# The issue orders of all five engines of a two-layer vision tower, laid out anew

**Profile.** The page is one execution under the profiler, slowest core; times in us unless marked ns, Lnnn a source line. Parts: engine busy times, 40 slices in busy tenths (PEclk is TensorE's granted clock), DMA queues, the critical chain, the costliest instruction groups (busy, mean ns, idle before and its releaser), DMA issues.

```text
span 474.7 us, 7990 instructions; the slowest of 8 cores (466.3 to 474.7 us)
## 1 busy us (share of the span) xinstructions
PE 436.6 (92%) x2912; PEld 191.9 (40%) x2912; DVE 348.8 (73%) x768; ACT 275.7 (58%) x547; POOL 148.6 (31%) x147
## 2 busy tenths in 40 slices
...
DMA packets 17849, 21.90 MB, mean 46 GB/s; under 512 B 7347, under 2 KB 15195, under 8 KB 17170
## 3 DMA queue, kind: packets, MB, share of 16 engines
...
q0 software_dynamic: 432, 1.18, 1.0%
...
...
## 4 chain that ended last, share of the span: by engine, by line
PE 61%; DVE 23%; DMA 6%; issue 4%; ACT 2%; POOL 2%; SPq 2%; DVEq 0%; ACTq 0%; POOLq 0%
PE banks L650 11%; PE banks L669 10%; PE banks L621 9%; DVE attn_mxp L761 9%; PE banks L1039 5%; PE banks L989 4%; DMA attn_ks<-attn_stack 3%; PE banks L253 3%; PE banks L1497 2%; DMA tok_x<-tok_x_dram 2%; PE banks L690 2%; ACT attn_probs L554 1%; SPq L488 1%; PE banks L1517 1%; PE banks L1384 1%
## 5 line engine op out<-in xcount | busy, mean ns | idle before, releaser
L761 DVE TENSOR_REDUCE attn_mxp<-banks 128x1 f32<-128x512 f32 (+3 forms) x320 | 177.0, 600 | 17.6 <-PE banks L621 10.5
L554 ACT ACTIVATE attn_probs<-banks 128x512 f32<-128x512 f32 (+3 forms) x320 | 150.6, 546 | 56.3 <-PE banks L650 22.0
L621 PE MATMUL banks<-attn_ks,attn_qs 99*128 99x512 bf16 (+4 forms) x320 | 105.4, 359 | 10.9 <-DVE attn_mxp L761 4.6
L669 PE MATMUL banks<-attn_qs,attn_ks 99*128 99x512 bf16 (+4 forms) x320 | 98.4, 351 | 1.8 <-ACT attn_probs L554 1.3
L650 PE MATMUL banks<-attn_probs,attn_v 128*32 128x512 f32 (+3 forms) x640 | 73.9, 550 | 0.2
L968 ACT ACTIVATE moe_hs<-banks,moe_b 128x512 f32<-128x512 f32 x64 | 43.2, 687 | 33.3 <-PE banks L1039 21.6
L621 PEld LDWEIGHTS banks<-attn_ks,attn_qs 128*128 128x128 bf16 (+1 forms) x320 | 31.0, 99 | 67.5 <-DVE attn_mxp L761 42.5
L72 POOL TENSOR_TENSOR norm_stat<-norm_stat,norm_mhalf 128x4 f32<-128x4 f32 x16 | 16.7, 1047 | 129.2 <-DVE norm_stat L66 129.0
L669 PEld LDWEIGHTS banks<-attn_qs,attn_ks 128*128 128x128 bf16 (+1 forms) x320 | 30.1, 98 | 50.3 <-ACT attn_probs L554 34.3
L1039 PE MATMUL banks<-norm_xt,moe_w1p 128*128 128x512 bf16 x192 | 49.1, 380 | 0.0
L922 POOL TENSOR_TENSOR moe_yt<-moe_yt,moe_yw 128x512 f32<-128x512 f32 x28 | 36.1, 1289 | 26.7 <-DVE moe_yw L1138 25.7
...
## 6 DMA issues: line engine op xcount, KB each, us to landing
...
tok_x<-tok_x_dram SPq DMA_DIRECT2D x2, 1024.0 KB, 14.3
...
```

The source lines that it names most:

```text
L554: act_e.activation(probs[:, GH * slot + j, 0:w], scores_t[:, n % SCORES, 0:w], ACT.Exp, scale=SCALE).then_inc(exp_done, 1)
L621: r = pe.matmul(out[:, 0:w], qs[b][0:K, qt // QT, hh // PACK, P * (qt % QT):P * (qt % QT) + P], ks[b][0:K, kh, hh, 0:w], start=True, stop= ...
L669: r = pe.matmul(into, ks[b][0:K, kt // 4, h0 + j, P * (kt % 4):P * (kt % 4) + P], qs[b][0:K, qh, (h0 + j) // PACK, q0 - 512 * qh:512], sta ...
L761: dve.tensor_reduce(mxp[:, k % 4, j, qt % QT, kh:kh + 1], banks[:, plan.bank[n], 0:w], AX.X, ALU.max)\
```

**Starting point.**

| | us |
|---|---|
| median of 2 runs (470.32 to 475.49) | 472.9 |
| the profiled execution | 476.49 |
| span of its slowest core, core 6 | 474.7 |
| spans of the 8 cores | 466.3 to 474.7 |
| busy in core 6: TensorE matmul / VectorE / ScalarE / GpSimd | 436.6 / 348.8 / 275.7 / 148.6 |
| TensorE idle, longest cause that a page line names (L621 for VectorE maxima) | 4.6 |
| VectorE row maxima over 512 columns from PSUM (L761), each of 224 | 0.680 |
| centring L60 on VectorE, 16 times: shortest / median / longest | 0.407 / 0.416 / 1.265 |
| scaling L122 of norm_xn, 8 times: shortest / median / longest | 0.373 / 0.426 / 1.490 |
| multiply L1106 at 218.96, 128x128, of the kind of L1108 | 0.28 |
| split L511 at 325.92, 128x512, on VectorE | 0.69 |

**Computes.**

```python
h = tok(x, W)                        # patches of 16, rfft, one matrix to 64 channels
h = h + attn0(layernorm(h), ...)     # causal, 8 heads of 8
h = h + moe(layernorm(h), ...)       # 16 experts, top 2, relu, inner residual and a layer norm of its own
h = h + attn1(layernorm(h), ...)     # full attention, 4 heads of 16
h = h + slice(layernorm(h), ...)     # softmax over 64 slices for 8 heads, attention among slice tokens

def attn(x, ...):
    q, k, v = heads(x @ w_qkv + b_qkv)
    att = softmax(where(causal, q @ k.T * hd ** -0.5, -inf))   # no mask in attn1
    return (att @ v) @ w_proj + b_proj

def moe(x, ...):
    vals, idx = top_k(x @ gate_w + gate_b, 2)
    out = relu(x @ w1[e] + b1[e]) @ w2[e] + b2[e]
    y = x + sum(softmax(vals) * out[idx])
    return layernorm(y) * gamma + beta
```

**Change tried.** All five strings hold new orders; the steps are the same ones, and no other line changes. The diff, cut: the orders of SyncE and GpSimd whole, of the others the start and, for VectorE, the stretches around the norms of the mixture and the second attention's splits (`c1.parts.1`).

- SyncE: the constants of the second attention (`c0.loads`, six loads) go from behind the first attention to between the two x loads.
- GpSimd: all of the mixture's weight splits (`m0.weights`) now stand ahead of `m0.root`; the mixture's `add`, the slice's `fold_x`, `weights` and `weigh` are placed anew.
- VectorE, ScalarE, TensorE: steps of neighbouring phases and images are interleaved anew.

```diff
--- before.py
+++ after.py
 PLAN1 = AttentionPlan(4, 16, False, early=52, free=(4, 5))
 
 SYNC_ORDER = """
-t0.load t1.load a0.loads a0.stack.1 a0.fetch.1 a0.fill a0.rows.0 m0.loads a0.rows.1-2 a1.stack.0 a1.fetch.0 a0.rows.3
-a1.stack.1 a1.fetch.1 a1.rows.0-3 c0.loads c0.stack.0 c0.fetch.0 a0.end c0.stack.1 c0.fetch.1 c0.rows.0 c1.stack.0
-c1.fetch.0 s0.loads c0.rows.1 c1.stack.1 c1.fetch.1 c1.rows.0-1 s0.add_h.0-1 s1.add_h.0-1 s1.finish c0.end
+t0.load c0.loads t1.load a0.loads a0.stack.1 a0.fetch.1 a0.fill a0.rows.0 m0.loads a0.rows.1-2 a1.stack.0 a1.fetch.0
+a1.stack.1 a0.rows.3 a1.fetch.1 a1.rows.0-3 c0.stack.0 c0.fetch.0 c0.stack.1 c0.fetch.1 c0.rows.0 c1.stack.0
+c1.fetch.0 s0.loads c0.rows.1 c1.stack.1 c1.fetch.1 c1.rows.0 a0.end c1.rows.1 c0.end s0.add_h.0-1 s1.add_h.0-1
+s1.finish
 """
 GPSIMD_ORDER = """
-a0.consts a0.root.0-1 a0.parts.1.0-2 a0.stack.1 m0.weights.0.0 a1.root.0 m0.weights.0.1-4 m0.weights.1.0
-a1.parts.0.0-2 a1.stack.0 a1.root.1 a1.parts.1.0-1 m0.weights.1.1-2 a1.parts.1.2 a1.stack.1 m0.root.0 m0.weights.1.3
-m0.root.1 m0.weights.1.4 m0.x1.0 m0.weights.2.0-1 m0.x1.1 m0.weights.2.2-3 m0.x1.2 m0.weights.2.4 m0.weights.3.0-4
-m1.root.0-1 m0.add.1-2 m1.x1.0-2 m0.add.3-7 m0.yroot.0 m0.add.9-10 c0.root.0 m0.add.11-13 c0.parts.0.0-1 m0.add.14
-c0.parts.0.2 m0.add.15 m0.yroot.1 m1.add.1 c0.root.1 m1.add.2-7 m1.yroot.0 m1.add.9-12 c1.root.0 m1.add.13-15
-m1.yroot.1 s0.loads c1.root.1 s0.fold_x s0.weights.0 s0.root.0-1 s0.x1.0-1 s0.weights.1-2 s0.x1.2 s0.weights.3-4
-s0.weigh.0-2 s1.root.0-1 s0.weigh.3 s1.x1.0-2 s0.weigh.4-7 s1.weigh.0 s0.bias s1.weigh.1-3 s1.bias s1.weigh.4-7
+a0.consts a0.root.0-1 a0.parts.1.0-2 a0.stack.1 m0.weights.0.0-2 a1.root.0 a1.parts.0.0-2 a1.root.1 a1.stack.0
+m0.weights.0.3-4 m0.weights.1.0 a1.parts.1.0-1 m0.weights.1.1 a1.parts.1.2 a1.stack.1 m0.weights.1.2-4
+m0.weights.2.0-4 m0.weights.3.0-4 m0.root.0-1 m0.x1.0-2 m1.root.0-1 m0.add.1 m1.x1.0-1 m0.add.2 m1.x1.2 m0.add.3-7
+m0.yroot.0 m0.add.9 c0.root.0 m0.add.10-13 c0.parts.0.0-1 m0.add.14 c0.parts.0.2 m0.add.15 m0.yroot.1 m1.add.1
+c0.root.1 m1.add.2-7 m1.yroot.0 m1.add.9-10 c1.root.0 m1.add.11-15 m1.yroot.1 c1.root.1 s0.fold_x s0.weights.0
+s0.loads s0.weights.1-2 s0.root.0-1 s0.x1.0 s0.weights.3 s0.x1.1-2 s0.weights.4 s0.weigh.0-2 s0.bias s1.root.0-1
+s0.weigh.3 s1.x1.0-2 s0.weigh.4-7 s1.weigh.0-5 s1.bias s1.weigh.6-7
 """
 SCALAR_ORDER = """
-t0.halves.0-1 t1.halves.0 a0.xt.0-1 a0.qk.0 a0.top.0 a0.qk.1 a0.top.1 t1.halves.1 a0.expand.0-2 a0.expand.4-6
-a0.rows.0 a0.exp.0.0-3 a0.exp.1.0-3 a0.exp.2.0-1 a0.rows.1 a0.exp.2.2-3 a0.exp.3.0-3 a0.exp.4.0-3 a0.exp.5.0 a0.keep.0
...
+t0.halves.0-1 a0.xt.0-1 a0.qk.0 a0.top.0 a0.qk.1 t1.halves.0 a0.top.1 a0.expand.0-1 t1.halves.1 a0.expand.2
+a0.expand.4-6 a0.rows.0 a0.exp.0.0-3 a0.exp.1.0-3 a0.exp.2.0-1 a0.rows.1 a0.exp.2.2-3 a0.exp.3.0-3 a0.exp.4.0-1
...
 """
 TENSOR_ORDER = """
-t0.load t0.halves.0-1 t0.join.0-1 t1.halves.0 a0.xt.0-1 a0.qk.0-1 t1.halves.1 a0.expand.0-3 a0.v a0.max.0.0-11
-t1.join.0 a0.max.0.12-13 t1.join.1 a0.max.0.14-15 a0.expand.4-7 a0.max.1.0-5 a0.rows.0 a0.max.1.6-14 a0.score.0.0-1
-a0.max.1.15 a0.max.2.0-1 a0.score.0.2-3 a0.max.2.2 a0.score.1.0-1 a0.max.2.3-5 a0.score.1.2 a0.max.2.6 a0.score.1.3
...
+t0.load t0.halves.0-1 t0.join.0-1 t1.halves.0 a0.xt.0-1 a0.qk.0-1 t1.halves.1 a0.expand.0-3 a0.v a0.max.0.0-14
+t1.join.0 a0.max.0.15 t1.join.1 a0.expand.4-7 a0.max.1.0-5 a0.rows.0 a0.max.1.6-14 a0.score.0.0-1 a0.max.1.15
+a0.max.2.0 a0.score.0.2-3 a0.max.2.1-2 a0.score.1.0 a0.max.2.3 a0.score.1.1-2 a0.max.2.4 a0.score.1.3 a0.max.2.5
...
 """
 VECTOR_ORDER = """
-a0.consts t0.load t0.join.0 a0.ln.0.0 t0.join.1 a0.ln.0.1 a0.ln.1.0 a0.ln.0.2 a0.ln.1.1 a0.ln.0.3-4 a0.ln.1.2-4
-a0.scale.0-1 a0.bias a0.parts.0.0-2 a0.expand.0 a0.expand.2-3 a0.max.0.0-15 t1.join.0 a0.part.0.0-1 a0.v_add
-a0.expand.4 a0.part.0.2 t1.join.1 a0.expand.6-7 a0.part.0.3-4 a1.ln.0.0 a0.max.1.0-15 a0.max.2.0-1 a0.part.1.0
-a0.max.2.2-3 a0.part.1.1 a0.max.2.4 a0.part.1.2 a0.max.2.5-6 a0.part.1.3 a0.max.2.7-8 a0.part.1.4 a0.max.2.9-17
...
-m0.weigh.0 m1.ln.1.1 m1.ln.0.2-3 m1.ln.1.2 m1.ln.0.4 m0.weigh.1 m1.ln.1.3-4 m1.scale.0 m0.weigh.2 m0.tables.10
-m1.scale.1 m0.weigh.3-5 m0.tables.11 m0.weigh.6 m1.top.0-2 m0.weigh.7 m1.top.3-7 m0.weigh.8 m1.top.8-10 m0.joined0
-m1.top.11 m0.yln.0.0-1 m1.top.12 m0.yln.0.2-3 m1.top.13 m0.yln.0.4 m1.top.14-15 m0.weigh.9 m1.top.16-17 m0.yscale.0.0
-m1.top.18 m0.yscale.0.1 c0.consts m1.top.19 m0.yscale.0.2 m1.top.20 m0.weigh.10 m0.yscale.0.3 m1.top.21 c0.ln.0.0-4
-m0.weigh.11 c0.scale.0 m0.weigh.12-15 m1.weigh.0 m0.joined1 m0.yln.1.0-4 m1.weigh.1 m0.yscale.1.0-3 c0.ln.1.0-4
-m1.weigh.2 c0.scale.1 c0.max.0.0-2 m1.weigh.3 c0.max.0.3 c0.parts.1.0-2 c0.max.0.4-5 m1.weigh.4 c0.max.0.6-7 c0.bias
...
-c0.max.1.24 m1.yscale.1.3 c1.ln.1.0 c0.max.1.25 c1.ln.1.1-3 c0.max.1.26 c1.ln.1.4 c0.max.1.27-28 c1.scale.1
-c0.max.1.29-31 c0.part.1.0 c1.max.0.0 c0.part.1.1-2 c1.max.0.1 c0.part.1.3-4 c1.parts.1.0-2 c1.max.0.2-9 c1.v_add
-c1.max.0.10 s0.temper c1.max.0.11 c0.sec.0 c1.max.0.12 c0.divide.0 c1.max.0.13-31 c1.max.1.0 c1.part.0.0 c1.max.1.1-3
...
+t0.load a0.consts t0.join.0 a0.ln.0.0-1 t0.join.1 a0.ln.0.2 a0.ln.1.0 a0.ln.0.3 a0.ln.1.1 a0.ln.0.4 a0.ln.1.2-4
+a0.scale.0-1 a0.parts.0.0-2 a0.expand.0 a0.expand.2-3 a0.v_add a0.max.0.0-15 t1.join.0 a0.part.0.0 t1.join.1
+a0.part.0.1 a1.ln.1.0 a0.part.0.2 a0.expand.4 a1.ln.0.0 a0.expand.6 a0.part.0.3 a0.expand.7 a1.ln.1.1 a1.ln.0.1
+a0.max.1.0-2 a0.part.0.4 a0.max.1.3-15 a0.max.2.0-2 a0.part.1.0 a0.max.2.3 a0.part.1.1 a0.max.2.4 a0.part.1.2
...
+m1.ln.1.0 m1.ln.0.0 m0.weigh.0 m1.ln.1.1 m1.ln.0.1-3 m1.ln.1.2 m1.ln.0.4 m1.ln.1.3 m0.weigh.1 m1.ln.1.4 m0.weigh.2
+m1.scale.0-1 m0.weigh.3 m0.tables.10-11 m0.weigh.4-6 m1.top.0-2 m0.weigh.7 m1.top.3-8 m0.weigh.8 m0.joined0 m1.top.9
+m0.yln.0.0 m1.top.10 m0.yln.0.1 m1.top.11 m0.yln.0.2 m1.top.12 m0.yln.0.3-4 m1.top.13-17 m0.yscale.0.0-2 m0.weigh.9
+m0.yscale.0.3 m0.weigh.10 c0.ln.0.0-4 m1.top.18-20 m0.weigh.11 c0.scale.0 m0.weigh.12 m1.top.21 m0.weigh.13-15
+m1.weigh.0 m0.joined1 m0.yln.1.0-4 m0.yscale.1.0-2 m1.weigh.1 m0.yscale.1.3 c0.ln.1.0-4 c0.scale.1 c0.consts
+m1.weigh.2 c0.max.0.0 m1.weigh.3 c0.max.0.1-2 c0.parts.1.0-2 c0.max.0.3-4 m1.weigh.4 c0.max.0.5-7 m1.weigh.5
...
+c0.max.1.21 m1.yscale.1.2 c0.max.1.22 m1.yscale.1.3 c0.max.1.23 c1.ln.1.0-1 c0.max.1.24 c1.ln.1.2 c0.max.1.25
+c1.ln.1.3-4 c0.max.1.26-27 c1.scale.1 c0.max.1.28-31 c0.part.1.0-4 c1.parts.1.0-2 c1.max.0.0-7 c1.v_add c1.max.0.8-26
+c0.sec.0 c1.max.0.27-29 c0.divide.0 c1.max.0.30-31 c1.part.0.0 s0.temper c1.max.1.0-1 c1.part.0.1 s0.fold_x c1.max.1.2
...
 """
```

More of the change, by code:

```diff
@@ L1652 @@
[L1652 to L1666, removed]
@@ new lines @@
+a0.keep.0 a0.exp.4.2-3 a0.exp.5.0-3 a0.exp.6.0-2 a0.rows.2 a0.exp.6.3 a0.exp.7.0 a1.xt.0 a0.exp.7.1-3 a1.qk.0 a1.top.0
+a0.keep.1 a0.exp.8.0-3 a0.exp.9.0-3 a0.exp.10.0-1 a1.xt.1 a0.exp.10.2-3 a1.qk.1 a0.exp.11.0-2 a1.top.1 a0.exp.11.3
+a0.exp.12.0-3 a0.exp.13.0-3 a0.exp.14.0-1 a0.rows.3 a0.exp.14.2-3 a0.exp.15.0-3 a0.exp.16.0 a0.keep.2 a0.exp.16.1-3
+a0.exp.17.0-3 a0.exp.18.0-3 a0.exp.19.0-3 a0.exp.20.0-3 a0.exp.21.0-1 a1.rows.0 a0.exp.21.2-3 a0.exp.22.0-3
+a0.exp.23.0-3 a1.exp.0.0-3 a1.exp.1.0 a0.keep.3 a1.exp.1.1-3 a1.exp.2.0-1 a1.rows.1 a1.exp.2.2-3 a1.exp.3.0-3
@@ new lines @@
+a1.exp.4.0-1 a0.yt a1.exp.4.2-3 a1.keep.0 a1.exp.5.0-3 a1.exp.6.0 a1.rows.2 a1.exp.6.1-3 a1.exp.7.0-3 a1.exp.8.0-3
+a1.keep.1 a1.exp.9.0-3 a1.exp.10.0-3 a1.exp.11.0-3 a1.exp.12.0-3 m0.x1.0 a1.exp.13.0-1 a1.rows.3 a1.exp.13.2-3 m0.x1.1
+a1.exp.14.0-2 m0.turn0 a1.exp.14.3 a1.exp.15.0-1 m0.turn1 a1.exp.15.2-3 a1.exp.16.0-3 a1.keep.2 a1.exp.17.0-3
+a1.exp.18.0-3 a1.exp.19.0-3 a1.exp.20.0-3 m0.top a1.exp.21.0-3 a1.exp.22.0-3 a1.exp.23.0-3 m0.gt a1.keep.3 m0.relu.0-3
+a1.yt m0.gates.0 m0.relu.4-5 m0.gates.1 m0.relu.6 m0.gates.2 m0.relu.7-9 m0.gates.3 m1.x1.0 m0.relu.10 m0.gates.4
@@ new lines @@
+m1.gates.10 m1.relu.21 m1.gates.11 m1.relu.22-25 m1.gates.12 m1.relu.26-29 m1.gates.13 m1.relu.30 c0.rows.0
+m1.gates.14 m1.relu.31 m1.gates.15 c1.xt.0 c1.qk.0 c1.top.0 c0.exp.0.0-3 c0.exp.1.0-3 c0.exp.2.0-3 c0.exp.3.0-3
+c0.exp.4.0-3 c0.exp.5.0-1 c1.xt.1 c0.exp.5.2-3 c1.qk.1 c1.top.1 c0.exp.6.0-1 c0.rows.1 c0.exp.6.2-3 c0.exp.7.0-3
+c0.exp.8.0-3 c0.keep.0 c0.exp.9.0-3 c0.exp.10.0-3 c0.exp.11.0-3 c0.exp.12.0-3 c0.exp.13.0-3 c0.exp.14.0-3
+c0.exp.15.0-2 c1.rows.0 c0.exp.15.3 c1.exp.0.0-2 c0.keep.1 c1.exp.0.3 c1.exp.1.0-3 c1.exp.2.0-2 c0.yt c1.exp.2.3
@@ new lines @@
+c1.exp.3.0-3 c1.exp.4.0-3 c1.exp.5.0-3 c1.exp.6.0-2 c1.rows.1 c1.exp.6.3 c1.exp.7.0-3 s0.x1.0 c1.exp.8.0-2 c1.keep.0
+c1.exp.8.3 s0.x1.1 c1.exp.9.0-3 c1.exp.10.0-3 s0.turn0 c1.exp.11.0-3 s0.turn1 c1.exp.12.0-3 c1.exp.13.0-3
+c1.exp.14.0-3 s0.exp.0 c1.exp.15.0-3 s0.exp.1 c1.keep.1 s0.exp.2 c1.yt s0.exp.3 s0.keep.0-1 s0.exp.4 s0.keep.2 s1.x1.0
+s0.exp.5 s0.keep.3 s1.x1.1 s1.turn0 s1.turn1 s0.exp.6 s0.keep.4 s0.exp.7 s0.keep.5 s1.exp.0 s0.sums s0.keep.6 s1.exp.1
+s0.keep.7 s1.exp.2 s1.keep.0 s0.qk s0.v_out s1.exp.3 s0.exps s1.keep.1 s1.exp.4 s1.keep.2 s0.turn_p s1.exp.5-7
@@ L1676 @@
```

(40 more changed lines are left out.)

187 lines of the change are left out of this document (100 added, 87 removed).

**After the run.** Faster: a run takes 4.2% less time than it did.

The kernel with the new orders takes 453.2 us (median of 11 runs), the kernel before 473.1 us (median of 10). The ratio is 0.958, 95% interval 0.954 to 0.961. The forecast was 469.3 us with a range of 462.5 to 475.5.

What follows compares the result with a forecast made beforehand. The prediction took TensorE to bound the kernel, busy 92% of the span. From 472.9 us it took 3.3 us of stretching and 0.7 us of other waits and added 0.4 us for the opening: 469.3 us, range 462.5 to 475.5.

Steps and rivals of the forecast that it cites:

- That the new orders act on stretched VectorE operations, and that these stand in waits of TensorE: VectorE operations with all operands in SBUF grow while GpSimd works; the chain of waits holds such operations, five counted.
- The size of the stretching, 5.4 us: Excess of five VectorE operations (L1108, L513, L122, L516, a centring): 1.0 + 1.7 + 1.0 + 0.9 + 0.8 us.
- 60% of it removed, 3.3 us: Of the 5.4 us excess on VectorE, the new orders were taken to remove 60%, 3.3 us.
- One microsecond of time for each of stretching, and busy times that stay: The 3.3 us of removed stretching came off the kernel time in full; engine busy times stay, only waits and stretched operations go.
- TensorE's other waits, 0.7 us: TensorE's many other short waits mostly move rather than vanish; 0.7 us gain expected, as PSUM-reading maxima keep 0.68 us.
- Some 10 us of TensorE's 38.1 us of idle time in the first x load, out of reach: At the opening, about 10 us of TensorE's 38.1 us idle is the first x load, which no order shortens.
- The slice's folds still stand near the splits that they stretched, and the mixture's additions beside the second normalisation: Slice folds stay near L513, mixture additions beside the second normalisation; hence only 60% of the excess removed.
- The mixture's weight splits moved earlier cost nothing: The mixture's weight splits, moved under the first attention's maxima, should cost nothing.
- 0.4 us for the constants ahead of the second x load: At the opening, 320 KB of later constants precede the second x load, which has some 5 us slack; 0.4 us cost.
- The strongest way to the other side, lists laid out for wrong durations: Strict TensorE and ScalarE orders put late operations ahead of ready ones, constants delay the opening 2 to 3 us; about 477 us.

**Why the forecast was wrong.**

The main cause of the 20 us is that VectorE operations no longer have to outlast a wide GpSimd operation beside them. With the old orders kept and 94 long GpSimd operations replaced by powers on a few columns (95.9 us in place of 103.4), the cores' median span fell from 467.4 to 454.6 us, 12.8 us of the 18.0 us to the new orders (449.4). The same replacement in the new orders brought at most 0.4 us. The other 5 to 6 us remain when nothing is stretched in either (454.6 against 449.0), so they are the interleaving's own. Stretching is, here as above, what VectorE operations take beyond the quick ones of their line and shape, summed over a core.

- **That the new orders act on stretched VectorE operations, and that these stand in waits of TensorE:** right. The Trainium skill, "SBUF — State Buffer", section "Who interferes with whom", says that a VectorE instruction with two SBUF inputs contends with a GpSimd instruction that reads SBUF, that copies and casts in their two-port modes also contend, and that tensor_reduce never does on this chip. By that rule, the traces agree where GpSimd's operation is wide: the product L1108 of two SBUF tiles took 1.31 us where its like takes 0.28, the cast L777 of 16 columns took 0.95 with GpSimd's old list, and the 224 row maxima over 512 columns, all reductions, took 0.68 us in the mean. They differ where it is narrow: powers on 2 to 8 columns read SBUF too, for about 1 us each, and with the long operations replaced none of the 351 VectorE operations that began under such a power, of kinds that were stretched elsewhere, was stretched. The measurement decides.
- **The size of the stretching, 5.4 us:** this is the step that failed; the term it led to was 3.3 us, and 12.8 us came back. It was added up from five pieces that the list of the longest pieces of the chain happened to show. Over all operations VectorE was stretched by 15.3 us in the median core. The rest sat in groups whose mean hid it: L783, 12 operations with a mean of 195 ns undisturbed, had a mean of 318, because one took 1.0 us and three about 0.5; and the 16 centrings a mean of 508 for a median of 416.
- **60% of it removed, 3.3 us:** the new orders cut the stretching from 15.3 to 5.0 us, 67%, so the share was fair. But the 5.0 us left cost nothing: with them taken away the new orders stayed at 449.4 us. In the new orders they stand where nothing on the path waits. So the whole 12.8 us came back, not 60%.
- **One microsecond of time for each of stretching, and busy times that stay:** near on the whole, since 15.0 us less of it with the old orders saved 12.8. But this is a mean of stretching on and off the path, and TensorE's clock is in it, for which the forecast had no term. TensorE stood at 1.2 GHz for 21.0 us before and 10.5 after, which is worth 5.3 us of busy time beside 13.1 us less of idle time. With the old orders and no stretching it was 11.3 us.
- **TensorE's other waits, 0.7 us:** too small by eight times, the second term that was mis-sized. Without stretching in either kernel the orders are still worth 5.6 us. New lists up to the mixture alone brought 4.8 us, part of it stretching, and kept it.
- **Some 10 us of TensorE's 38.1 us of idle time in the first x load, out of reach:** misread. In the profiled core TensorE was idle for 4.1 us before its first matmul on x (2.2 to 5.0 us in the eight cores), so more of the idle time could be acted on than was allowed for.
- **The slice's folds still stand near the splits that they stretched, and the mixture's additions beside the second normalisation:** half right. The splits L513 and L516, 128x512, are back at 0.68 and 0.69 us in the mean, while the eight scalings L122 of norm_xn keep part of their excess (549 ns in the mean, from 702, and 0.42 us undisturbed).
- **The mixture's weight splits moved earlier cost nothing:** no cost is seen, and they seem to gain. With GpSimd's whole list put back, in which part of them stand behind the norm's power, the kernel took 10.5 us more, with one wait of 2.85 us behind two stretched operations of 16 columns, one of them beside a weight split. The splits were not moved back by themselves.
- **0.4 us for the constants ahead of the second x load:** small, as forecast. With SyncE's list put back the kernel took 452.2 us against 453.2, on another chip.
- **The strongest way to the other side, lists laid out for wrong durations:** not seen. TensorE's idle time fell in all four stages.

Two things are not settled. The powers were 7.5 us shorter in sum than what they replaced, and what that alone gives in the old orders was not measured; the new orders gained at most 0.4 us from it. And it is open how the 5 to 6 us of interleaving divide between the lists of TensorE, VectorE and ScalarE. An exchange of one of them alone was not run.
